# Router logits with tokens in rows, and Pool, ScalarE and VectorE work dealt anew, in a routed expert layer

### Which function is being tuned?

```python
xn = layernorm(x)
# branch 1: linear attention-like mix
h = layernorm(xn) * ln_w + ln_b
Q, K, V = split(h @ W_in + b_in)             # 256 -> 3 * 256
Q, K = rope_half(Q), rope_half(K)
A = sum over tokens of a batch (K / norm(K) * V)
s = (A * Q) @ W_out + b_out + xn
# branch 2: 8 experts, 2 for each token
logits = xn @ gate_weight.T                  # 256 -> 8
top_v, top_i = top_k(softmax(logits), 2); top_v /= sum(top_v)
for each expert e:
    gate, up = split(xn @ gate_up_proj[e].T) # 256 -> 2 * 512
    acc += weight[:, e] * ((silu(gate) * up) @ down_proj[e].T)
out = x + s * silu(acc)
```

### Which lines change?

The logits are computed with the tokens as the stationary operand: each tile gives 128 rows of 16 values (high and low part of the gate's weights, 8 experts each), with no copy through ScalarE and no turn back; VectorE adds the two parts. The factor that the logits were multiplied by is now applied to the second-largest gap alone. The products of the shift stand between the turns of the batches 2 and 3 and the first logits. The low parts of the input weights are taken by Pool and not by VectorE, and Pool normalises 7 tiles in place of 10 (ScalarE 9 in place of 6). ScalarE normalises batch 3 in place of VectorE. The ranks are read in PSUM, without a copy to SBUF, and the slots of the first choice have an instruction and a semaphore count of their own. ScalarE does the norms of batch 0 and 1 ahead of copying the queries out. In the last stage the sums run one ahead, and the last two tiles are summed, multiplied and stored each for itself.

```diff
-LOGITS = ((0, 1), (2, 3), (4, 5), (6,), (7,))
-POOL_TILES = 10
-DVE_BATCHES = (3, 5, 7)
+POOL_TILES = 7
+DVE_BATCHES = (5, 7)
+PIECES = [slice(t, t + 2) for t in range(0, NT - 2, 2)] + [slice(t, t + 1) for t in (NT - 2, NT - 1)]
...
 Pool, behind the factors
+            for k in range(KD):
+                pool.wait_ge(s_wh, k + 1)
+                pool.tensor_tensor(win_l[:, k, :], winf[:, k, :], win_h[:, k, :].bitcast(F32),
+                                   ALU.subtract).then_inc(s_wl, 1)
...
+            pool.wait_ge(s_slots, 1)
             for t in range(NT):
                 scatter(0, t)
+            pool.wait_ge(s_slots, 2)
...
 ScalarE
-            normalise(4); normalise(5)
+            for t in range(4, 8):
+                normalise(t)
             turned_high(2)
             normalise(8); normalise(9)
             turned_high(3)
-            logits_out(0)
+            normalise(12); normalise(13)
             turned_high(4)
-            normalise(12); normalise(13)
             high_weights(0)
             turned_high(5)
             high_weights(1)
-            logits_out(1)
             turned_high(6)
             turned_high(7)
-            logits_out(2)
-            logits_out(3)
-            logits_out(4)
...
-            act.activation(rt[:, 7, :], rt[:, 2, :], ACT.Exp).then_inc(s_ex, 1)
+            act.activation(rt[:, 7, :], rt[:, 6, :], ACT.Exp).then_inc(s_ex, 1)
             act.activation(unused[:, 2:3], ones[:, 0:1], ACT.Sqrt)
+            copy_right(0)
             high_part(0, 0)
-            copy_right(0)
-            queries_out(0, 0)
             norms(0)
-            queries_out(0, 1)
             high_part(0, 1)
-            queries_out(1, 0)
-            queries_out(1, 1)
-            queries_out(2, 0)
-            queries_out(2, 1)
+            for g in range(2):
+                queries_out(g, 0)
+                queries_out(g, 1)
             for b in range(1, B):
                 copy_right(b)
...
                 norms(b)
                 if b == 1:
+                    queries_out(2, 0)
+                    queries_out(2, 1)
...
 TensorE
-            def logits(q):
-
-                if q == 0:
+            def logits(b):
+
+                if b == 0:
                     pe.wait_ge(s_wgl, 1)
-                first, many = LOGITS[q][0], len(LOGITS[q])
-                pe.wait_ge(s_hTl, first + many)
-                if logit_bank(q) is bank[6]:
-                    past(pe, s_lT, q)
-
-                o = logit_bank(q)[:, 0:many * S]
-                tokens = [[a[:, first:first + many, :, k, :] for k in range(KD)] for a in (hT_h, hT_l)]
-                pe.matmul(o[0:2 * E, :], wg[:, 0, :], tokens[0][0], start=True, stop=False)
-                for k in range(KD):
-                    pe.matmul(o[0:E, :], wg_h[:, k, :], tokens[1][k], start=False, stop=False)
-                pe.matmul(o[0:2 * E, :], wg[:, 1, :], tokens[0][1], start=False, stop=True).then_inc(s_logit, 1)
-
-            def logit_rows(q):
-                pe.wait_ge(s_lT, q + 1)
-
-                for t in range(TPB * LOGITS[q][0], TPB * (LOGITS[q][-1] + 1)):
-                    ins = pe.matmul(bank[7][:, t * E:(t + 1) * E], lT[:, t * P:(t + 1) * P],
-                                    cst[0:2 * E, C_BOTH:C_BOTH + E], start=True, stop=True)
-                ins.then_inc(s_rows, 1)
+                pe.wait_ge(s_hTh, b + 1)
+                pe.wait_ge(s_hTl, b + 1)
+                for u in range(TPB):
+                    t = TPB * b + u
+                    for i, a in enumerate((hT_h, hT_l)):
+                        for k in range(KD):
+                            ins = pe.matmul(bank[7][:, 2 * E * t:2 * E * (t + 1)], a[:, b, u, k, :], wg[:, k, :],
+                                            start=(i + k == 0), stop=(i + k == KD))
+                ins.then_inc(s_logit, 1)
...
             for part in range(1, KD + 1):
                 shift(0, 2 * D, part)
                 shift(2 * D, 3 * D, part)
-            turn_h(2)
-            logits(0)
-            turn_h(3)
+                turn_h(part + 1)
+                logits(part - 1)
...
-            turn_h(4)
-            keep_warm(bank[5][:, 0:P], 4)
-            logits(1)
-            turn_h(5)
-            logit_rows(0)
-            turn_h(6)
-            turn_h(7)
-            logits(2)
-            logit_rows(1)
-            logits(3)
-            pe.wait_ge(s_wf, 1)
-            keep_warm(bank[4][:, 0:P], 2)
-            logits(4)
-            logit_rows(2)
-            logit_rows(3)
-            logit_rows(4)
+            for b in range(2, B - 2):
+                turn_h(b + 2)
+                logits(b)
+            logits(B - 2)
+            logits(B - 1)
             pe.wait_ge(s_wl, KD)
...
 VectorE
             moments(3)
-            normalise(3)
             moments(4)
             turned_low(2)
+            turned_low(3)
             whole_weights()
-            turned_low(3)
             normalise(5)
             turned_low(4)
             normalise(7)
-            low_weights(0)
-            turned_low(5)
-            low_weights(1)
-            turned_low(6)
-            turned_low(7)
+            for b in range(5, B):
+                turned_low(b)
...
-                dve.wait_ge(s_rows, len(LOGITS))
-                dve.wait_ge(s_dev, 1)
-                link(dve.tensor_tensor(et(lgs[:, :]), bank[7][:, 0:ET].rearrange("p (t e) -> p e t", e=E),
-                                       bc(dev2[:, :], NT), ALU.mult))
+                dve.wait_ge(s_logit, B)
+                both_parts = bank[7][:, 0:2 * ET].rearrange("p (t n e) -> p n e t", n=2, e=E)
+                link(dve.tensor_copy(et(tmp[:, :]), both_parts[:, 1, :, :]))
+                link(dve.tensor_tensor(et(lgs[:, :]), both_parts[:, 0, :, :], et(tmp[:, :]), ALU.add))
...
-                dve.tensor_reduce(m2, te(slot[:, :]), AX_X, ALU.max).then_inc(s_second, 1)
-                dve.wait_ge(s_second, 1)
+                dve.tensor_reduce(m2, te(slot[:, :]), AX_X, ALU.max).then_inc(s_below, 1)
+                dve.wait_ge(s_below, 1)
+
+                dve.wait_ge(s_dev, 1)
+                dve.tensor_tensor(rt[:, 6, :], m2, dev2[:, :], ALU.mult).then_inc(s_second, 1)
...
-                dve.tensor_copy(ranks[:, :], bank[7][:, 0:ET + E]).then_inc(s_ranks, 1)
...
-                link(dve.tensor_scalar(blk_beg[:, :], blk_beg[:, :], float(P), None, ALU.mult))
-                link(dve.tensor_tensor(et(slot[:, :]), et(ranks[:, 0:ET]),
-                                       blk_beg[:, :].rearrange("p (e a) -> p e a", a=1).broadcast_to([P, E, NT]), ALU.add))
+                link(dve.scalar_tensor_tensor(
+                    et(slot[:, :]), blk_beg[:, :].rearrange("p (e a) -> p e a", a=1).broadcast_to([P, E, NT]), float(P),
+                    et(bank[7][:, 0:ET]), ALU.mult, ALU.add))
...
-                link(dve.tensor_tensor(slots_f[:, 0, :], slots_f[:, 0, :], slots_f[:, 1, :], ALU.subtract))
-                dve.tensor_copy(slots_i[:, :, :], slots_f[:, :, :]).then_inc(s_slots, 1)
+                dve.tensor_tensor(slots_i[:, 0, :], slots_f[:, 0, :], slots_f[:, 1, :], ALU.subtract).then_inc(s_slots, 1)
+                dve.tensor_copy(slots_i[:, 1, :], slots_f[:, 1, :]).then_inc(s_slots, 1)
...
             for k in range(LEAD):
                 sum_rows(k)
-            for k in range(NT // 2):
-                finish(k)
-                if k + LEAD < NT // 2:
-                    sum_rows(k + LEAD)
+            for n in range(len(PIECES)):
+                if n + 1 >= LEAD and n + 1 < len(PIECES):
+                    sum_rows(n + 1)
+                finish(n)
```

More of the change, by code:

```diff
@@ L65 @@
 C_IDENT = 0
-C_BOTH = C_IDENT + P
-C_UPPER = C_BOTH + E
+C_UPPER = C_IDENT + P
 C_COS = C_UPPER + P
@@ L154, in moe_mix_kernel @@
         slot = sb("slot", [P, ET])
-        ranks = sb("ranks", [P, ET + E])
         rt = sb("rt", [P, 8, NT])
@@ L206, in moe_mix_kernel, with gate_of @@
         gate = st_gu[:, :, :].rearrange("p k c -> p (k c)").rearrange("p (n t d) -> p n t d", n=GATES, t=2)
+        def gate_of(n):
+            tiles = PIECES[n]
+            return gate[:, tiles.start // 2 % GATES, tiles.start % 2:tiles.start % 2 + tiles.stop - tiles.start, :]
         work_a = sb("work_a", [P, 4608])
@@ L240, in moe_mix_kernel @@
         yo = cut(2, D)
-        lT = work_j[0:2 * E, 2048:4096]
         hn = work_j[:, 0:NORM_RING * D].rearrange("p (t d) -> p t d", t=NORM_RING)
@@ L273, in moe_mix_kernel @@
         s_h = sem("s_h"); s_h_dve = sem("s_h_dve"); s_xn = sem("s_xn"); s_xn_act = sem("s_xn_act"); s_hTp = sem("s_hTp"); s_hTh = sem("s_hTh"); s_hTl = sem("s_hTl")
-        s_logit = sem("s_logit"); s_lT = sem("s_lT"); s_rows = sem("s_rows"); s_pick = sem("s_pick"); s_pos = sem("s_pos"); s_ranks = sem("s_ranks")
+        s_logit = sem("s_logit"); s_pick = sem("s_pick"); s_pos = sem("s_pos"); s_below = sem("s_below")
```

(60 more changed lines are left out.)

### What does the profiler show before the change?

One profiled execution on the slowest core, in us unless ns is written; L12 is line 12 of the kernel. 1 busy time (PEld: TensorE's weight loads), 2 busy tenths in 40 slices (PEclk: granted clock), 3 DMA queues, 4 the chain that ended last, 5 costly groups with the idle time before them and its releaser, 6 DMA issues.

```text
span 287.4 us, 6367 instructions
## 1 busy us (share of the span) xinstructions
PE 273.0 (95%) x1704; PEld 240.1 (84%) x1705; DVE 163.5 (57%) x405; ACT 134.3 (47%) x299; POOL 195.3 (68%) x175
## 2 busy tenths in 40 slices
PE   7789999998898999999999999999999999999991
PEld 7457989987796898989898888888888989898990
DVE  3696794997374766666666343343334333434876
ACT  3556956657734645464545343434343434332320
POOL 3879937777788698099699099359329507777750
PEclk9689999999899999999999999999999999999998
DMA  6999999367326437216417316645821124545564
GB/s 202 388 362 350 356 385 343 111 236 247 133 85 216 154 73 247 69 57 203 129 57 238 95 56 213 192 131 168 267 98 57 40 61 144 165 117 140 166 184 146
DMA packets 33922, 50.88 MB, mean 177 GB/s; under 512 B 3057, under 2 KB 29425, under 8 KB 32882
## 3 DMA queue, kind: packets, MB, share of 16 engines
q1 hardware_dynamic: 28816, 32.52, 34.5%
q0 software_dynamic: 4800, 18.09, 20.4%
q10 hardware_dynamic: 290, 0.08, 0.1%
HBM read 28.48 MB, written 22.21 MB: 176 GB/s over the span
## 4 chain that ended last, share of the span: by engine, by line
PE 72%; POOL 11%; DVE 6%; issue 5%; DMA 3%; ACT 1%; SPq 0%; POOLq 0%; DVEq 0%; ACTq 0%
PE bank L969 35%; PE bank L991 18%; POOL rows L478 10%; PE bank L978 5%; PE bank L931 3%; PE bank L942 3%; DMA rows<-xn,slots_i 2%; PE bank L864 2%; PE bank L934 2%; PE bank L842 1%; PE bank L818 1%; DMA xs<-in_x 1%; DVE st_gu L1386 1%; ACT work_j L586 1%; DMA xg<-rows 1%
## 5 line engine op out<-in xcount | busy, mean ns | idle before, releaser
L969 PE MATMUL bank<-gu_h,parts_j 128*128 x312 | 102.4, 409 | 0.0
L969 PEld LDWEIGHTS bank<-gu_h,parts_j 128*128 128x128 f32 x312 | 56.4, 191 | 10.8 <-issue 0.2
L969 PE MATMUL bank<-gu_l,parts_j 128*128 x156 | 62.1, 398 | 0.0
L1315 DVE TENSOR_TENSOR parts_j<-bank,parts_j 128x512 fp32r<-128x512 f32 x39 | 27.0, 692 | 56.3 <-ACT parts_j L732 56.3
L991 PE MATMUL bank<-dn_h,parts_j 128*128 x312 | 56.6, 279 | 0.3 <-DVE parts_j L1315 0.3
L991 PEld LDWEIGHTS bank<-dn_h,parts_j 128*128 128x128 f32 x312 | 50.2, 188 | 4.0 <-issue 0.5
L737 ACT ACTIVATE work_j<-bank 128x256 f32<-128x256 f32 x39 | 15.0, 384 | 78.4 <-PE bank L991 78.4
L1309 DVE SCALAR_TENSOR_TENSOR work_j<-bank,wrow,work_j 128x512 f32<-128x512 f32 x39 | 29.3, 751 | 38.5 <-PE bank L969 38.5
L504 POOL TENSOR_TENSOR gu_h<-st_gu,ones 128x2048 fp32r<-128x2048 f32 x6 | 21.6, 3599 | 36.0 <-PE bank L991 36.0
L991 PE MATMUL bank<-dn_l,parts_j 128*128 x156 | 43.7, 280 | 0.0
L478 POOL DMA_INDIRECT rows<-xn,slots_i x32 | 31.3, 980 | 13.5 <-issue 12.5
(11 more groups left out here) (172 smaller groups left out, 476.0 us busy)
## 6 DMA issues: line engine op xcount, KB each, us to landing
st_gu<-in_w_gu POOLq DMA_DIRECT2D x6, 1024.0 KB, 5.3
rows<-parts_j SPq DMA_DIRECT2D x1, 5304.0 KB, 27.2
xg<-rows SPq DMA_DIRECT2D x39, 136.0 KB, 2.2
given<-parts_j SPq DMA_DIRECT2D x1, 4992.0 KB, 22.5
given<-work_j SPq DMA_DIRECT2D x39, 128.0 KB, 1.8
work_j<-in_w_dn POOLq DMA_DIRECT2D x6, 512.0 KB, 4.3
st_gu<-in_w_gu SPq DMA_DIRECT2D x2, 1024.0 KB, 9.3
work_a<-in_x SPq DMA_DIRECT2D x4, 512.0 KB, 4.2
```

Source lines behind the costliest of these rows:

```text
L969: ins = pe.matmul(bank[2 * up + u][:, :], a[:, u, k, :], c, start=(n == 0), stop=(n == 3 * KD - 1))
L1315: dve.tensor_tensor(dT_l[:, u, :, :], bank[4][:, :], dT_h[:, u, :, :].bitcast(F32), ALU.subtract).then_inc(s_dT, 1)
```

### What were the times without the change?

| | |
|---|---|
| time, median of 3 runs | 289.75 us |
| time of the profiled execution | 289.25 us |
| its span | 287.4 us |
| TensorE busy | 273.0 us (95%) |
| VectorE busy | 163.5 us (57%) |
| ScalarE busy | 134.3 us (47%) |
| Pool busy | 195.3 us (68%) |
| chain that ended last | PE 72%, POOL 11%, DVE 6%, issue 5%, DMA 3% |

### Faster or slower?

New time over old: 1.0163, so slower.

| | before | changed |
|---|---|---|
| time, median | 290.31 us (289.11 to 291.24, 4 runs) | 294.78 us (293.77 to 296.53, 4 runs) |
| ratio | | 1.0163, 95% interval 1.0098 to 1.0228 |
| time of the profiled execution | 289.25 us | 295.11 us |
| its span | 287.4 us | 293.3 us |
| mean granted TensorE clock | 0.979 | 0.957 |

What follows compares the result with a forecast made beforehand. TensorE was taken to set the pace once the expert jobs run, and routing to Pool's 32 successive scatters ahead of them. Sum: 289.75 - 2.7 (front) - 1.0 (end) = 286.05 us; forecast 286.1 us, range 284.8 to 288.2.

Steps and rivals of the forecast that it cites:

- the price of the thin products: Logits behind the last batch: eight products at 0.122 us each, about 1.0 us, so the logits come 2.6 us earlier.
- The rival: The 64 new products cost TensorE some 0.2 us each with own weight loads: 5 us more, 291.5 us; chance 0.05.
- The front: Everything ahead of the first scatter: 2.7 us gained, provided TensorE comes about as early.
- The choice: VectorE, between logits and slots: one more small operation before the choice and one inside it, about 0.6 us together.
- Ranks and slots: VectorE ahead of the first scatter: three or four operations saved, about 0.8 us; slots some 2.8 us earlier, at 37.4.
- Pool: Ahead of the scatters: seven tiles take 8.6 us, two subtractions 3.6, so Pool is done when it was.
- These low parts: Pool's subtractions, which the projections wait for: done near 27.7 instead of 30.0 us, so TensorE gains 2.3.
- The end: Behind the last sum: sums one ahead finish one pair sooner, though the last sum is split; 1.0 us gained.

### Why was the prediction wrong?

Forecast were 286.1 us (284.8 to 288.2), and 294.78 us came: the direction was wrong.

- **The step that failed: the price of the thin products.** The forecast priced the eight logit products behind the last batch at 0.122 us each, a price read at full clock, and concluded that the logits would come 2.6 us earlier and the projections 2.3 us; that the clock could change was no term of it. In the changed kernel a thin product takes 0.21 us and the projections of two batches 8.55 us instead of 5.8, since the granted clock was 0.50 (1.2 GHz) from 22.3 to 39.3 us; the old kernel ran that stretch at 1.00 (2.4 GHz). The logits came 3.2 us later, the first scatter 4.7 us and the jobs' late rows 6.0 us; 1.2 of these 6.0 us arose between the first and the 17th scatter, and why is open.
- **The main cause** is that TensorE lost its full clock between 22 and 39 us. The change had taken from it, between 16 and 33 us, its wide products (the old logit products of 256 and 512 columns and six fp32 products of a tile of ones) and left it turns and products of 16 columns, with a wait of 2.06 us for VectorE. With that wait filled by eight wide products of ones, whose results nobody reads, the kernel took 290.3 us instead of 294.8, and in the profiled run the late rows came at 87.6 us and not at 93.7. With the same 2 us filled by 17 thin products it took 294.2 us, and the clock fell at 21.7 us, just as they ended. With the wait removed by swapping two steps of VectorE it took 293.8 us. So it isn't idleness alone, and the busy column doesn't show it. That the width of the products is what counts is the likely reading, but the wide ones also differ from the thin in type (fp32 against fp32r) and data, which was not separated.
- **The two fillers of the old kernel** had their worth elsewhere. With them taken out it took 293.1 us, but in the profiled run the first scatter (41.05 us) and the late rows (87.70 us) came no later. The clock fell to 0.50 from 86.9 to 93.8 us, at a wait of 2.9 us for the late rows, and the jobs lost 2.6 us by it. So the fillers alone don't explain the changed kernel's late scatter; the wide logit products, which that run kept, are the other thing that the change removed.
- **The rival had the direction right, for another reason.** The forecast gave a slower kernel a chance of 0.05: 291.5 us, if a thin product cost some 0.2 us through a load of the stationary operand of its own. The price was right (0.21 us), but at full clock, with the wide filler ahead of them, 24 such products took 2.58 us, 0.11 each; it was the clock that nearly doubled it, and the projections' price too, which the rival left at full speed. It stood without the term that made it likely: the diff removes two calls that are there to keep the clock up, and the forecast didn't ask what they were for.
- **The front at full clock** was mis-sized as well. Forecast 2.7 us; in the run with the wide filler, where the clock dipped only from 29.2 to 32.6 us, the first scatter was 0.8 us earlier than in the old kernel and the late rows reached TensorE 0.15 us earlier. The logits gained 2.0 us there. The choice took 1.0 us more, where 0.6 was forecast for new operations (in the changed kernel itself only 0.1 more, 5.83 us), and the ranks came out of TensorE, behind 7.35 us of projections, no sooner. Ranks and slots took 0.7 us less, as forecast (0.8), and from slots to scatter passed 0.8 us more, which is open. Where the clock held all the way, at the price of 1.6 us of fillers among the logits, the first scatter came no earlier than in the old kernel (41.54 us). And TensorE's own earliness was worth nothing: it waited 3.35 us for the late rows, and the fall of the clock behind that wait cost the jobs 1.6 us.
- **Pool** was forecast rightly: seven tiles took 8.46 us (forecast 8.6), with the low parts of the weights it was done at 35.2 us and then waited for VectorE. These low parts, for which the projections were forecast to wait until 27.7 us, were ready at 26.7 us, and in the old kernel at 25.3; in both the projections began only behind the logits, at 33.3 and 30.0 us, so this wait was never the one that counted.
- **A term that wasn't in the sum:** the jobs. Each takes 4.900 us instead of 4.853, 1.67 us over the stretch, though no line of theirs changed. With the removed tensor of the ranks and the eight removed columns of constants put back unused, a job took 4.853 us again, with the rest of the change in place. Some buffers of the jobs lie 576 bytes lower per partition without them; which of them matters was not tried.
- **The end** gave more than forecast: 1.76 us between the same two points of the traces, and 1.6 us between them with the last stage alone, against 1.0. (That kernel took 287.2 us, a ratio of 0.9914, interval 0.9878 to 0.995, more than 1.6 us explain; of its front nothing was changed, and the rest stays open.) The term was mis-sized: behind the last sum stood three multiplications and three additions of two tiles each, 4.66 us from the start of that sum to the last addition, and now two of each for single tiles, 1.99 us; the last sum itself came some 1.3 us later, counted from the split of the last job.

The sum by the traces: +6.0 (front) + 1.7 (jobs) - 1.8 (end) = +5.9 us, 287.4 to 293.3.

The Trainium skill, in "TensorE: Matmul & The Clock Gate", What's actually happening, says that the throttled state is the default and activity releases it, by how busy the engine has been of late. The traces agree with both levels, 0.50 and 1.00. The section HAM oscillation of the same page of the Trainium skill puts the fall down to idle gaps of TensorE; here the clock fell at 29.2 us, with the wide filler in place, though TensorE had been busy without a gap since 22.3 us, and it stayed low from 16 to 39 us in a run without a gap there, so the measurement decides.

### What carries over to other kernels?

Before replacing wide products by thin ones, or removing products that feed nothing, look at the granted clock of that stretch and behind it: a price per product read at 1.00 nearly doubles at 0.50 (0.11 and 0.21 us here), for every product until the clock is back. Test a suspected loss of clock by putting a few wide products into the suspect place; if two microseconds of useless work make the kernel faster, look at the clock first. And see where on the chain the clock is low: between 69 and 81 us TensorE had to wait for the late rows afterwards anyway, while ahead of the routing and in the jobs the half clock cost time. And when an untouched loop changes its pace, put the old tensor layout back before looking for a cause in the schedule.

### What did the runs show of the hardware?

- The granted clock of TensorE fell from 1.00 to 0.50 while its records were gapless: at 29.2 us, with no gap since 22.3 us, behind turns and 40 products of 16 columns, 1.1 us into products of 256 columns. Ahead of that stretch 2.0 us of 128-column fp32 products of ones held the clock; 2.0 us of 16-column fp32r products in their place did not (0.50 from 21.7 us on).
- A wait of 1.79 us between turns and products of 512 columns left the clock at 1.00, and so did the waits of 1.1 to 2.0 us for the late rows in six profiled runs. In a wait of 2.9 us for them (84.8 to 87.7 us) it fell at 86.9 us and came back at 93.8; behind one of 3.35 us (84.9 to 88.3 us) it was at 0.50 from 89.9 to 93.3 us.
- The same kernel differs from run to run: 287.81 to 293.99 us in ten runs with the gap filled, at mean granted clocks of 0.962 to 0.981, against 287.09 to 287.71 us in five runs of the old front with the new end. One run of each was profiled, so that falls of the clock make this difference is not shown, and why the latter was so steady is open.
- Matmuls of the jobs at clock 1.00 were 1% slower in one placing of the tensors than in another (4.900 and 4.853 us a job), the same to a nanosecond or less on average in each of the four profiled runs of either placing.
